# Macaron block with routed experts and an S4D convolution: two groups in one convolution, four banks for the first product, transposes in the output banks, Toeplitz transfers on SyncE, side work in pieces

## Chip, cores and metric

The kernel runs on one core of one Trainium2 chip. The metric is the time of one execution on the device in microseconds. A core has five engines with queues of their own: TensorE (PE; its weight loads are PEld), VectorE (DVE), ScalarE (ACT), GpSimd (POOL) and SyncE (SP), and 16 DMA engines that serve all queues.

## The reference

The input x is (16, 256, 128): 16 sequences of 256 tokens with 128 channels. Three layers are added to it in turn.

```python
x = x + 0.5 * ffn(layernorm(x))      # routed experts
x = x + s4d(layernorm(x))            # long convolution over time
x = x + 0.5 * ffn(layernorm(x))      # the same experts again

def ffn(x):                          # 8 experts, 128 -> 512 -> 128, the best 2 of each token
    gate = softmax(x @ Wg + bg)
    h = relu(x @ W1[e] + b1[e]); y = h @ W2[e] + b2[e]
    scores, idx = top_k(gate, 2)
    return sum(y[idx] * softmax(scores))

def s4d(x):                          # per channel d a kernel of 256 taps from 64 states
    kernel[d, k] = sum_n C*B_bar * exp(log_A_bar[d, n] * k)
    return causal_convolution(x, kernel) + D * x
```

## The kernel before

**Groups and blocks.** The 4096 tokens are 32 tiles of 128. Eight tiles, four sequences of two tiles each, are a group; there are G = 4 groups. Each group goes through the experts twice, so there are NQ = 8 passes q: q = 0 to 3 before the convolution, q = 4 to 7 after it. In a pass a router writes each token twice into the DRAM tensor `slot_x[q]`, sorted by expert, each expert's part rounded up to 128 slots. That makes NSB = 23 blocks of 128 slots per pass and 184 blocks in all; a block has one expert, whose number is read from `etab`.

**A block on the engines.** SP loads rows of two blocks at a time (`load_rows`, a pair; 12 pairs per pass) into `xs`. PE transposes them (`transpose_rows`) into one bank, ScalarE copies them to `xt` (`copy_rows`). PE makes 12 matmuls of 128 columns for the hidden layer (`hidden`; three products of high and low fp16 parts over four chunks); ScalarE applies ReLU and writes the high half (L566), VectorE the low half (`expert_hidden`, L795); PE makes 13 matmuls for the output (`output`); ScalarE scales them into `ysb` (L574), and GpSimd scatters them by an indirect DMA to `pair_y[q]` (`scatter_outputs`, L468). There are HRING = 3 hidden banks, YRING = 2 output banks, one bank for the transposes (XB) and two for all side work (MB); YS = 6 result buffers and XSR = 8 pairs of rows. PE's order is hidden(n+2), transposes of a pair whose first block is at most n+4, output(n), side work of place n.

**Side work.** Each other piece of work has a place, a number in blocks, in the tables MID, ROUTE, LAST and POWERS (L92 to L122). On each engine a `Side` object holds its pieces in order, and after block n `side.upto(n)` runs all whose place is at most n. All queues are in order, so a piece that waits holds the blocks behind it. Per pass q there are: the normalisation (statistics, `deviations`, `normalise`, `split` into fp16 parts in `xrow`), the router (`transposes`, `logits`, `route`, `prefix_counts`), 16 row scatters on GpSimd (L460), one every 0.7 blocks from ROUTE[q]["scatter"] on, run three blocks early, and, when the 23 blocks are through, two loads and combinations into `xa` (`load_outputs`, `combine`). For each group m, from place 27 + 28 m on, the combination, the norm, a reversal of time within a tile by matmul (`reverse`), and the convolution follow.

**Convolution.** Per channel the Toeplitz matrix is 128 x 512 fp16 (high and low part of two tiles of taps), read from the padded kernel `kern_d` in DRAM. `load_toeplitz(c)` brings 8 channels (1 MB) into slot c % 7 of `toep`, and waits for the convolution of chunk c - 7 (`s_cv`) when the slot was used. All 64 loads (16 per group) are issued by ScalarE's queue, the first seven at place 32.1. Per channel and group PE makes four matmuls of 16, 8, 4 and 8 columns (`conv`, L1080 to L1083); 32 channels fill a bank, which VectorE empties in four operations (`conv_output`). The taps themselves are made at the start by 64 exponentials on ScalarE and 64 multiply-adds on VectorE, in 16 steps of four (`kernel_powers`, `kernel_sums`), at places 0.5 to 26.

**Prologue.** SP loads x of group 0, the gate weights, W1 (2 MB), the last row of W1 to all partitions (2 MB), the gate bias once VectorE has subtracted (`s_wgsub`), W2, the other x. ScalarE's queue loads the S4D parameters and issues the fills of `slot_x` with an empty pattern `pad` (1.5 MB each; the last six at places 0.1 to 7.6). VectorE subtracts the last row from W1 (L883), makes route(0), the maxima of the weights for their scales, and the low parts (L923).

**What sets the order around the change:** the place tables, the ring sizes, and the in-order queues of SP (row loads, output loads, stores), of ScalarE (ReLU, copies, norms, Toeplitz issues) and of GpSimd.

## Time and profile before

| | us |
|---|---|
| median of 3 runs | 674.04 (673.14 to 676.81) |
| the profiled execution | 675.67 |
| its span (first to last instruction) | 673.9 |

| engine | busy us | share of the span |
|---|---|---|
| TensorE | 443.3 | 66% |
| VectorE | 378.6 | 56% |
| GpSimd | 319.2 | 47% |
| ScalarE | 306.7 | 46% |

The profile is of one execution. Line numbers are those of the kernel printed above. TensorE's matmuls overlap, so their spacing, not the duration of one, tells what they cost. The granted clock is a share of 2.4 GHz and was 0.857 over the whole. L1015 is the helper through which all matmuls go, L1029 and L1095 are transposes. "ACTq" and "SPq" are the sequencers of these engines while they wait or issue. The page shows 132.66 MB moved by DMA, 79.44 MB of them on ScalarE's queue.

### The profile page before, as it was taken

The numbers are of one execution on the slowest core, as the hardware profiler recorded it, in microseconds if no ns is written. First come the engines' busy times: TensorE is split into PE (matmuls) and PEld (weight loads), VectorE is DVE, ScalarE is ACT, GpSimd is POOL, SyncE is SP. The second block draws the span as 40 slices with busy tenths as digits, with TensorE's granted clock in tenths as the row PEclk, the third lists the DMA queues.
The fourth block names the chain that finished last, engine by engine and source line by source line (L and its number), as shares of the span: only waits on it lengthen the run. The fifth ranks groups of instructions, "written<-read, shape, count | busy, mean of one in ns | idle before, by whom it ended". The sixth has DMA issues, their size and how long they took to land.

```text
span 673.9 us, 19817 instructions
## 1 busy us (share of the span) xinstructions
PE 443.3 (66%) x7502; PEld 420.9 (62%) x7502; DVE 378.6 (56%) x1152; ACT 306.7 (46%) x694; POOL 319.2 (47%) x372
## 2 busy tenths in 40 slices
PE   0100268687271978679876969877789879854891
PEld 0100267576261977668876958866678769854891
DVE  8398579999380323677314794226883476620542
ACT  3005459598240521648222855125482357531671
POOL 3044014777774421335752427722357525575662
PEclk9999998678756978898988879978898889885996
DMA  8933058322429999811999515999149923312613
GB/s 304 316 94 89 11 224 337 99 75 67 128 86 347 308 381 383 285 45 54 352 379 381 168 40 165 382 381 344 53 127 344 370 60 110 108 54 76 177 54 114
DMA packets 132292, 132.66 MB, mean 197 GB/s; under 512 B 9318, under 2 KB 123110, under 8 KB 131177
## 3 DMA queue, kind: packets, MB, share of 16 engines
q10 hardware_dynamic: 68294, 79.44, 33.4%
q1 hardware_dynamic: 53924, 31.35, 16.6%
q0 software_dynamic: 9984, 20.60, 8.8%
q8 instruction: 65, 1.06, 0.7%
q14 instruction: 25, 0.20, 0.1%
HBM read 96.24 MB, written 35.12 MB: 195 GB/s over the span
## 4 chain that ended last, share of the span: by engine, by line
PE 30%; DVE 25%; issue 11%; DMA 9%; POOL 9%; ACT 8%; ACTq 6%; SPq 1%; POOLq 0%; DVEq 0%
PE bank L1015 28%; ACTq L505 6%; POOL slot_x L460 5%; POOL pair_y L468 4%; DVE hl L795 3%; DMA wg<-in_L_ffn_bg_dram 3%; DMA yg<-pair_y 2%; DVE st L692 2%; ACT hh L566 2%; PE bank L1095 2%; DMA toep<-kern_d 2%; ACT xn L515 1%; DMA pair_y<-ysb,xs 1%; DVE wparts L889 1%; DVE xa L803 1%
## 5 line engine op out<-in xcount | busy, mean ns | idle before, releaser
L468 POOL DMA_INDIRECT pair_y<-ysb,xs x184 | 180.8, 983 | 258.7 <-ACT ysb L574 225.1
L795 DVE SCALAR_TENSOR_TENSOR hl<-bank,hh 128x512 f16<-128x512 f32 x184 | 125.9, 688 | 224.3 <-ACT hh L566 223.4
L1015 PE MATMUL bank<-w2h,hh 128*128 x736 | 154.6, 240 | 58.5 <-DVE hl L795 57.7
L1015 PE MATMUL bank<-xt,w1h 128*128 128x128 f16 x1472 | 167.1, 240 | 28.4 <-ACT xt L560 16.0
L566 ACT ACTIVATE hh<-bank 128x512 f16<-128x512 f32 x184 | 109.7, 596 | 147.7 <-PE bank L1015 104.4
L1015 PE MATMUL bank<-w2l,hh 128*128 x736 | 154.6, 240 | 2.2 <-issue 2.2
L1015 PE MATMUL bank<-xt,w1l 128*128 128x128 f16 x736 | 154.5, 240 | 1.6 <-issue 1.6
L1015 PE MATMUL bank<-w2h,hl 128*128 x736 | 154.6, 240 | 0.4 <-issue 0.4
L1015 PEld LDWEIGHTS bank<-xt,w1h 128*128 x1472 | 126.9, 108 | 37.6 <-ACT xt L560 26.3
L460 POOL DMA_INDIRECT slot_x<-xrow,slots x128 | 126.0, 984 | 38.6 <-issue 29.4
L1015 PEld LDWEIGHTS bank<-w2h,hh 128*128 128x128 f16 x736 | 80.2, 109 | 65.2 <-DVE hl L795 64.0
L574 ACT ACTIVATE ysb<-bank,xs 128x128 f32<-128x128 f32 x184 | 67.6, 368 | 70.5 <-PE bank L1015 57.4
L1015 PEld LDWEIGHTS bank<-w2l,hh 128*128 128x128 f16 x736 | 80.5, 109 | 3.1 <-issue 3.1
L1015 PEld LDWEIGHTS bank<-xt,w1l 128*128 x736 | 80.4, 109 | 0.8 <-issue 0.8
L1015 PEld LDWEIGHTS bank<-w2h,hl 128*128 128x128 f16 x736 | 80.2, 109 | 0.0
L1015 PE MATMUL bank<-xrow,toep 128*128 128x8 f16 (+2 forms) x2048 | 65.2, 180 | 7.6 <-issue 7.0
L515 ACT ACTIVATE xn<-xa,nmr,rstd 128x128 f32<-128x128 f32 x96 | 41.4, 485 | 62.4 <-DVE nmr L709 54.5
L1015 PEld LDWEIGHTS bank<-xrow,toep 128*128 128x128 f16 x2048 | 62.8, 99 | 8.3 <-issue 7.7
L1095 PE MATMUL bank<-ident,xs 128*127 128x128 f16 x368 | 42.9, 245 | 21.4 <-DMA xs<-slot_x 14.3
L560 ACT ACTIVATE xt<-bank 127x512 f16<-127x512 f16 x96 | 55.4, 577 | 2.2 <-PE bank L1095 2.2
L1095 PEld LDWEIGHTS bank<-ident,xs 128*127 128x127 f16 x368 | 34.4, 160 | 23.7 <-DMA xs<-slot_x 15.2
L1029 PE MATMUL bank<-ident,xrow 128*127 128x128 f16 x128 | 14.6, 267 | 45.3 <-DVE xrow L723 43.0
(161 smaller groups left out, 473.5 us busy)
## 6 DMA issues: line engine op xcount, KB each, us to landing
toep<-kern_d ACTq DMA_DIRECT2D x64, 1024.0 KB, 11.7
slot_x<-pad ACTq DMA_DIRECT2D x8, 1495.0 KB, 7.8
xs<-slot_x SPq DMA_DIRECT2D x88, 130.0 KB, 2.9
yg<-pair_y SPq DMA_DIRECT2D x32, 256.0 KB
toep<-in_L_ffn_W_dram SPq DMA_DIRECT2D x2, 2048.0 KB, 21.2
pair_y<-ysb,xs POOLq DMA_INDIRECT x184
xa<-in_L_attn_x_dram SPq DMA_DIRECT2D x4, 512.0 KB, 4.9
slot_x<-xrow,slots POOLq DMA_INDIRECT x128
```

Of the source, the lines that this page charges most:

```text
L460: pool.indirect_dma_start(out=slot_x[q], out_offset=bass.IndirectOffsetOnAxis(ap=slots[:, q % 2, k, i:i + 1].bitcast(U32), axis=0), in_=xr ...
L468: pool.indirect_dma_start(out=pair_y[n // NSB], out_offset=bass.IndirectOffsetOnAxis(ap=target, axis=0), in_=ysb[:, n % YS, :], in_offset= ...
L505: act.dma_start(toep[:, slot * TC:(slot + 1) * TC, :], src[:, b * TC:(b + 1) * TC, :]).then_inc(s_toep[slot], 16)
L515: A.activation(xn[:, m % XN, :], xa[:, g * TG + i, :], ACT.Identity, scale=rstd[:, i:i + 1], bias=nmr[:, i:i + 1]).then_inc(s_xn, 1)
L560: A.activation(dst, src, ACT.Copy).then_inc(s_xtc, 1)
L566: A.activation(hh[:, n % HRING, :], HB[n % HRING][:, :], ACT.Relu).then_inc(s_relu, 1)
L574: A.activation(ysb[:, n % YS, :], YB[n % YRING][:, 0:D], ACT.Copy, scale=weight).then_inc(s_ya, 1)
L692: ins = V.bn_stats(st6[:, i, :], xa[:, g * TG + i, :])
L795: V.scalar_tensor_tensor(hl[:, n % HRING, :], HB[n % HRING][:, :], 0.0, hh[:, n % HRING, :], ALU.max, ALU.subtract).then_inc(s_hl, 1)
L1015: return nc.tensor.matmul(o, lhsT=a, rhs=b, start=start, stop=stop)
L1029: last = nc.tensor.transpose(b[:, h, s, :], xhl[g][:, 4 * u + h, s, 0:CH], ident16[:, :])
L1095: last = nc.tensor.transpose(xb[0:CH, a, s, :], xsf[:, np % XSR, a, s * D:s * D + CH], ident16[:, :])
```

## The change

1. **Convolution of two groups at once.** A Toeplitz matrix serves groups 2m and 2m+1: 16 tiles are columns of one matmul, high and low parts accumulate in the same columns. Per channel there are six matmuls (16, 16, 16, 8, 8, 8 columns). VectorE empties a bank in two operations. Combination places are 32, 50, 82 and 96; a pair's convolution begins at MID[2m+1]["end"] (58.9 and 104.9) and takes 0.2 blocks per chunk. The routers of passes 4 to 7 start at 66.9, 73.3, 112.9 and 119.3.
2. **Toeplitz transfers** have 4 channels (0.5 MB), 18 slots, 32 chunks per pair, and are issued by SP; so are all eight fills. Row loads are issued two blocks earlier.
3. **Banks.** The transposes go into unused columns of the output banks; the hidden layer has four banks, and PE and ScalarE run it three blocks ahead. PE waits for the copy of a pair's transposes before the same bank's next output.
4. **Side work** is cut into more pieces; VectorE takes at most two per block unless one is a block late, ScalarE runs its side work two steps later in its own count. The powers are 32 steps of two from place 6 on, 1.2 apart. Row scatters come every 0.5 blocks, passes 5 and 7 five blocks later.
5. **Prologue.** Gate weights, bias and last row load first, on ScalarE's queue; the difference of W1 is made by GpSimd before its first row scatters; group 1's statistics and deviations move in, S4D rates and weights move out to place 3.

```diff
-TC = 8
+TC = 4
 TCHUNKS = D // TC
-TRING = 7
-XSR, XTR, HRING, YRING, YS, YG, XN = 8, 3, 3, 2, 6, 2, 4
+TRING = 18
+XSR, XTR, HRING, YRING, YS, YG, XN = 8, 3, 4, 2, 6, 2, 4
+AHEAD = HRING - 1
 EW, EBITS = 8, 3
 WORDS = -(-NSB // EW)
-KCH = 4
+KCH = 2
+KRING, KSUMS = 4, 4
...
+for m in range(0, G, 2):
+    NORMS += [("conv", m), ("conv", m + 1), ("router", G + m), ("router", G + m + 1)]
...
+STEP = [-2, -1]
+for _n in range(BLOCKS):
+    if len(STEP) < NQ * PAIRS and first_block(len(STEP)) <= _n + AHEAD + 2:
+        STEP.append(_n)
+PAIR_AT = {n: np for np, n in enumerate(STEP)}
...
-    def upto(self, block):
-        while self.at is not None and self.at <= block:
+    def upto(self, block, most=None):
+        n = 0
+        while self.at is not None and self.at <= block and (most is None or n < most or self.at <= block - 1):
             self.at = next(self.pieces, None)
+            n += 1
...
+CONV_STEP = 0.2
+MID = [conv_places(at) for at in (32, 50, 82, 96)]
+CONV = [MID[2 * m + 1]["end"] for m in range(G // 2)]
+ROUTE = [router_places(at) for at in (-20, -8, 5, 18)]
+for at in CONV:
+    end = at + TCHUNKS * CONV_STEP + TO_DVE + 0.1
+    ROUTE += [router_places(end), router_places(end + 6.4)]
+for at in (ROUTE[5], ROUTE[7]):
+    at["scatter"] += 5
 LAST = [{"comb": (G + m + 1) * NSB + 4} for m in range(G)]
-POWERS = {"at": 0.5, "step": 1.6}
+RATES = 3
+POWERS = {"at": 6, "step": 1.2}
 KERNEL = POWERS["at"] + KCHUNKS * POWERS["step"] + 2
-SCALES = max(KERNEL + 0.1, ROUTE[G - 1]["route"] + 1)
...
-        HB, YB, XB, MB = bank[0:HRING], bank[3:5], bank[5], bank[6:8]
-        xb = XB[:, 0:2 * P].bitcast(F16).rearrange("p (a s t) -> p a s t", a=2, s=2)
+        HB, YB, MB = bank[0:HRING], bank[4:6], bank[6:8]
+        xb = [YB[n % YRING][:, D:D + 2 * P].bitcast(F16).rearrange("p (a s t) -> p a s t", a=2, s=2) for n in range(YRING)]
...
+            def load_toeplitz(c):
+                b, slot = c % TCHUNKS, c % TRING
+                if c >= TRING:
+                    sp.wait_ge(s_cv, c - TRING + 1)
+                src = bass.AP(kern_d.tensor, 2, [[2, P], [2 * KPAD, P], [1, 2 * LENGTH]])
+                sp.dma_start(toep[:, slot * TC:(slot + 1) * TC, :], src[:, b * TC:(b + 1) * TC, :]).then_inc(s_toep[slot], 16)
...
+                sp.wait_ge(s_kst, 16)
+                sp.wait_ge(s_wready, 2 * HC)
+                for q in range(NQ):
+                    sp.wait_ge(s_fill[q], 16)
+                for c in range(TRING):
+                    yield KERNEL + 2 + 0.55 * c
+                    load_toeplitz(c)
+                for c in range(TRING, G // 2 * TCHUNKS):
+                    m, i = divmod(c - TRING, TCHUNKS)
+                    at = CONV[m] + i * CONV_STEP + 0.5
+                    yield max(at, CONV[0] + 12 + c - TCHUNKS) if c >= TCHUNKS and m == 0 else at
+                    load_toeplitz(c)
+
+            def fills_side():
+                for q in range(2, NQ):
+                    yield 3 + (q - 2) * 2
+                    fill(q)
...
-            sp.dma_start(wg1[:, :], wg).then_inc(s_wg, 16)
-            sp.dma_start(wgb[:, :], wg[D - 1:D, :].to_broadcast([P, E])).then_inc(s_wg, 16)
+            load_x(1)
             sp.dma_start(w1st.rearrange("p (e h) -> p e h", e=E), w1.rearrange("e c h -> c e h")).then_inc(s_w1, 16)
             sp.dma_start(w1b.rearrange("p (e h) -> p e h", e=E),
                          w1[:, D - 1:D, :].rearrange("e a h -> a e h").to_broadcast([P, E, HID])).then_inc(s_w1b, 16)
-            sp.wait_ge(s_wgsub, 1)
-            sp.dma_start(wg1[CH:P, :], bg.rearrange("(a e) -> a e", a=1)).then_inc(s_bg, 16)
+            sp.wait_ge(s_pad, 1)
+            fill(0)
             sp.dma_start(w2st.rearrange("p (j c) -> p j c", c=D),
                          w2.rearrange("e (k p) c -> p (e k) c", k=HC)).then_inc(s_w2, 16)
-            load_x(1)
-            sp.wait_ge(s_w1sub, 1)
+            sp.wait_ge(s_w1, 16)
             sp.dma_start(w1st[CH:P, :], b1.rearrange("(a e) h -> a (e h)", a=1)).then_inc(s_b1, 16)
+            fill(1)
...
-                side.upto(first_block(np) - 7)
+                side.upto(first_block(np) - 9)
...
+            pool.wait_ge(s_w1, 16)
+            pool.wait_ge(s_w1b, 16)
+            PL.tensor_tensor(w1st[0:CH, :], w1st[0:CH, :], w1b[0:CH, :], ALU.subtract).then_inc(s_w1sub, 1)
+            pool.wait_ge(s_w1sub, 1)
...
+            act.dma_start(wg1[0:CH, :], wg[0:CH, :]).then_inc(s_wg, 16)
+            act.dma_start(wg1[CH:P, :], bg.rearrange("(a e) -> a e", a=1)).then_inc(s_wg, 16)
+            act.dma_start(wgb[0:CH, :], wg[D - 1:D, :].to_broadcast([CH, E])).then_inc(s_wg, 16)
...
+                if STEP[np] >= 0:
+                    act.wait_ge(s_y, STEP[np] + 1)
...
+            for n in range(BLOCKS + AHEAD):
+                if n < BLOCKS:
+                    relu(n)
+                if n >= AHEAD:
+                    output(n - AHEAD)
+                    if n - AHEAD in PAIR_AT:
+                        copy_rows(PAIR_AT[n - AHEAD])
+                side.upto(n - 2)
...
-                link(V.tensor_copy(part, bk[:, 0, :, :]))
-                V.tensor_tensor(part, part, bk[:, 1, :, :], ALU.add).then_inc(s_cve, 1)
+                scale = kinv[:, b * CB:(b + 1) * CB].rearrange("p (a c) -> p a c", a=1).to_broadcast([P, 2 * TG, CB])
+                V.tensor_tensor(part, MB[b % 2][:, :].rearrange("p (t c) -> p t c", t=2 * TG), scale, ALU.mult).then_inc(s_cve, 1)
                 dve.wait_ge(s_cve, n + 1)
-                scale = kinv[:, b * CB:(b + 1) * CB].rearrange("p (a c) -> p a c", a=1).to_broadcast([P, TG, CB])
-                link(V.tensor_tensor(part, part, scale, ALU.mult))
-                dst = xa[:, m * TG:(m + 1) * TG, b * CB:(b + 1) * CB]
+                dst = xa[:, 2 * m * TG:2 * (m + 1) * TG, b * CB:(b + 1) * CB]
                 link(V.tensor_tensor(dst, dst, part, ALU.add))
...
                 expert_hidden(n)
-                side.upto(n)
+                side.upto(n - 1, 2)
...
-                    both = xhl[m][:, :, :, d].rearrange("p t s -> p s t")
-                    mm(bk[:, :, :, c], th0, both, True, False)
-                    mm(bk[:, :, 1::2, c], th1, xhl[m][:, 0::2, :, d].rearrange("p t s -> p s t"), False, False)
-                    mm(bk[:, 0, 1::2, c], tl1, xhl[m][:, 0::2, 0, d], False, False)
-                    last = mm(bk[:, 0, :, c], tl0, xhl[m][:, :, 0, d], False, True)
+                    high, low = xpair[m][:, :, 0, d], xpair[m][:, :, 1, d]
+                    all_tiles, second = bk[:, :, d % CB], bk[:, 1::2, d % CB]
+                    mm(all_tiles, th0, high, True, False)
+                    mm(all_tiles, th0, low, False, False)
+                    mm(all_tiles, tl0, high, False, False)
+                    mm(second, th1, high[:, 0::2], False, False)
+                    mm(second, th1, low[:, 0::2], False, False)
+                    last = mm(second, tl1, high[:, 0::2], False, True)
...
-                if n + 2 < BLOCKS:
-                    hidden(n + 2)
-                if loaded < NQ * PAIRS and first_block(loaded) <= n + 4:
-                    transpose_rows(loaded)
-                    loaded += 1
+                if n + AHEAD < BLOCKS:
+                    hidden(n + AHEAD)
+                if n >= YRING:
+                    pe.wait_ge(s_ya, n - YRING + 1)
+                if n in PAIR_AT:
+                    transpose_rows(PAIR_AT[n])
+                if n - YRING in PAIR_AT:
+                    pe.wait_ge(s_xtc, PAIR_AT[n - YRING] + 1)
...
```

## Rows read from the trace of the kernel before

**Rows 1.** Busy time of each engine, page part 1 (share of span, instructions).

```profile
PE 443.3 (66%) x7502; PEld 420.9 (62%) x7502; DVE 378.6 (56%) x1152; ACT 306.7 (46%) x694; POOL 319.2 (47%) x372
```

**Rows 2.** ReLUs (L566) in stretches: us, ACT busy (count), clock, DMA share, GB/s.

```profile
85.00:144.00 59.00, 10.80 (x18) 0.77 0.52 197
144.00:201.00 57.00, 9.10 (x16) 0.77 0.33 95
201.00:225.00 24.00, 2.98 (x6) 0.70 1.01 343
225.00:272.00 47.00, 6.84 (x12) 0.89 1.03 355
272.00:318.00 46.00, 10.27 (x18) 0.85 0.38 118
318.00:367.00 49.00, 6.57 (x11) 0.88 1.04 358
507.00:545.00 38.00, 5.97 (x10) 0.91 0.94 320
545.00:603.00 58.00, 14.86 (x25) 0.88 0.30 85
603.00:621.00 18.00, 1.20 (x2) 0.54 0.29 82
621.00:661.00 40.00, 13.74 (x23) 0.99 0.35 103
```

**Rows 3.** Chain of waits, 640 to 650: start us, us, what.

```profile
642.68 2.80 PE bank L1015 x50
645.48 0.24 PE bank L1095 x4
```

**Rows 4.** Timeline of PE from 225 us: start, us, engine, line, operation.

```profile
227.91 1.97 PE L1015 MATMUL bank<-xrow,toep 128*128 128x16 f16 x64
```

**Rows 5.** Timeline of ScalarE, 194 to 222 us.

```profile
201.55 16.59 ACTq L505 DMA_DIRECT2D toep<-kern_d  x6
```

**Rows 6.** Line L505, the Toeplitz issues: min/median/max ns.

```profile
L505 ACTq DMA_DIRECT2D toep<-kern_d x64: 366/2788/4782, 201.1 to 528.6; - x64
```

**Rows 7.** DMA issues, page part 6: count, size, us to landing.

```profile
toep<-kern_d ACTq DMA_DIRECT2D x64, 1024.0 KB, 11.7
```

**Rows 8.** Line L336, the row loads, in 318 to 367 us.

```profile
DMA to landing us min/median/max: 6.2/6.3/6.3
```

**Rows 9.** Chain of waits, 157 to 159 us and 611 to 616 us.

```profile
157.09 0.96 POOL slot_x L460
158.35 0.96 POOL pair_y L468
...
611.20 2.26 DMA slot_x<-xrow,slots
613.65 2.20 DMA xs<-slot_x
```

**Rows 10.** Chain of waits from 7 us to the first blocks.

```profile
7.75 19.43 DMA wg<-in_L_ffn_bg_dram
...
28.10 4.42 DVE toep L883
...
68.50 1.21 DVE yg L917
...
74.80 0.89 ACT xn L515 x2
```

**Rows 11.** Timeline of GpSimd, 35 to 42 us, idle time in brackets.

```profile
39.59 0.19 POOL L458 COPY xrow<-tail 128x8 int32<-128x8 int32 x1 [30.51 <-DVE tail L782]
```

**Rows 12.** Timeline of VectorE, 168 to 186 us.

```profile
182.35 0.75 DVE L802 SCALAR_TENSOR_TENSOR xa<-yg,wsc,xa 128x512 f32<-128x512 f32 x1 [11.21 <-DMA yg<-pair_y]
```

**Rows 13.** VectorE groups by form: count, busy us, mean ns, idle before.

```profile
L795 DVE SCALAR_TENSOR_TENSOR hl<-bank,hh 128x512 f16<-128x512 f32 x184 | 125.9, 688 | 224.3 <-ACT hh L566 223.4
L810 DVE COPY cvt<-bank 128x256 f32<-128x256 f32 x16 | 6.7, 417 | 5.5 <-PE bank L1015 5.5
```

229 lines of the change are left out of this document (98 added, 131 removed).

## The prediction

> **What bounds the kernel now.** I read the busy shares first [rows 1]: PE 66%, VectorE 56%, ScalarE 46%, GpSimd 47%. No engine bounds the whole, so the stages had to be priced one by one. The table of stretches [rows 2] does that: it counts the ReLUs, one per block of 128 slots, and gives clock and DMA rate. Two readings of PE give the floor. In the last stretch two blocks take 50 matmuls in 2.80 us and four transposes in 0.24 us [rows 3]: 3.04 us, 1.52 us per block at the full 2.4 GHz (granted clock 0.99 in 621:661). 64 convolution matmuls take 1.97 us [rows 4], 0.030 us each, though they have 4 to 16 columns.
>
> Each stretch less 1.52 us per ReLU is its excess (a few ReLUs stand in two stretches). The stretches fall in four kinds:
> - Opening, 85:144 and 144:201: 31.6 + 32.7 = 64 us.
> - First Toeplitz loads, 201:225: 14.9 us. ScalarE's sequencer stands 16.6 us in six DMA issues [rows 5]; no ReLU runs meanwhile.
> - Convolutions, four stretches at 320 to 368 GB/s, the third like the first two: 28.8 + 32.3 + 30.3 + 22.8 = 114 us. 16 transfers of 1.049 MB at 355 GB/s need 47.3 us, and the stretch 225:272 is 47 us. PE would need 12 x 1.52 + 512 x 0.030 = 33.6 us. The DMA rate ends last, and ScalarE carries it to PE: 64 issues with a median of 2.79 us [rows 6] stand in front of its ReLUs.
> - Side work (norms, routing, combining), 272:318, two alike between 367 and 507, and 545:603. First and last have an excess of 18.6 and 20.0 over 18 and 25 blocks; I take 19 for each, 75 us over about 80 blocks, and 15.0 us of 603:621, where PE waits for rows.
>
> **The change part by part,** against the span of 673.9 us.
>
> *Toeplitz and convolution.* Two groups are convolved with one pass over the matrices: 64 transfers of 1.049 MB [rows 7] become 64 of 0.524 MB, 33.5 MB less. Per channel and pair 6 matmuls stand for 8, so 1536 for 2048, all under 17 columns: 46 us for 61 at 0.030. A pair's convolution has 32 chunks in 6.4 blocks: 32 x 24 x 0.030 = 23 us plus 9.7 us of blocks, 33 us. The ring holds 18 chunks, so 14 are fetched inside it: 7.3 MB, 21 us at 355 GB/s, hidden. What is late next is PE: excess 2 x 23 = 46 instead of 114, **-68 us** (ends -40, where every chunk still waits for its transfer, and -75).
>
> *Issues on SyncE.* ScalarE loses its 64 issues; the stall of 201:225 goes, **-15 us** (0 to -16.6). The issues now stand before row loads on SP, and eight pool fills move there too. Row loads land in 6.2 us beside Toeplitz traffic today, on another queue [rows 8], and 2.2 us without it (613.65 in [rows 9]); Toeplitz transfers take 11.7 us [rows 7]. Rows are requested 9 blocks ahead and transposed 5 ahead (7 and 4 before): 4 blocks of cover, 6 us at the clean pace, 20 in a convolution. The 18 first chunks are 9.4 MB, 27 us over about ten blocks, so I book **+5 us** there (0 to 25). SP's waits for the convolution (s_cv), for the stored kernel and for all fills have row and output loads queued behind them, and PE's transposes wait for those; the same four blocks cover them.
>
> *Prologue.* The gate bias landed 19.43 us after its issue, because SP's queue held the weights; then 1 us of gate parts and the difference L883 of 4.42 us put route(0) at 32.5 [rows 10]. Bias and gate now go first on ScalarE's queue and the difference goes to GpSimd. What is late next is the chain of norm, split, transposes and copy, to which group 1's statistics are added in front of route(0); it was over before the bias landed at 27.2, and I estimate its end at 23.5: -9. Later the kernel weights leave VectorE and a deviation chain of like length enters. From the last bias (69.7) to the first xn at 74.80 [rows 10] VectorE made norm 1's statistics; these 5.1 us go but for a handoff: -4. Sum **-13 us** (ends -5, if w2's transfer or the three small gate loads, which VectorE now awaits before its first statistics, end later, and -16). The difference on GpSimd: not below VectorE's 4.4; above, I allow 15 us. GpSimd is idle for 30.5 us until 39.59 [rows 11], so 15 from about 22 still ends before its cover does. Behind its wait for the weights stand group 0's row scatters; without the cover they slip by what is over, and the first blocks with them.
> The Trainium skill (GPSIMD Engine Reference, Engine selection) puts elementwise work with two inputs on VectorE, as GpSimd is about 2x slower; by it the step takes some 9 us (an estimate), and no row here shows the operation. By the rule alone the move is a loss of 4.4 us of engine time; by the trace it is hidden. The sum stays.
>
> *Scatters.* GpSimd starts an indirect DMA every 1.26 us [rows 9] (157.09 and 158.35), and two row scatters per block (step 0.5, before 0.7) make 3.8 us per block. A window of 16 is 8 blocks, 24 x 1.26 = 30.2 us. Places decide what it costs. Group 7's window ended 4 to 5 blocks ahead of its need, and PE stood: excess 15.0, the scatter's landing 2.26 and the row load's 2.20 at its end [rows 9]. Now windows 4 and 6 end at GpSimd's blocks 86 and 132, while PE transposes their rows at steps 87 and 133: no margin. Each costs 30.2 + 4.5 - 8 x 1.52 = 22.5 us, less up to 7.5 of side work beside it: 15 to 22.5, I take 18, twice: +36. Windows 5 and 7 have margin, but only six result buffers decouple them: 30.2 - 6 x 1.26 = 22.7 against 12.2: 0 to 10.5, I take 5 each: +10. The 15.0 goes. **+31 us** (12 to 51).
>
> *Opening.* 64 kernel powers over 38 blocks instead of 26, starting at block 6; the first combination at place 32 instead of 27, where VectorE waited 11.2 us for its outputs [rows 12]; the scatter windows apart instead of back to back. The 11.2 goes, and 4 of the rest: **-15 us** (0 to -30).
>
> *Side work.* Each convolution block needs two VectorE operations of 512 elements, 8 x 2 x 0.69 = 11 us, for 16 x 4 x 0.42 = 27 us [rows 13]; pieces are split and held to two per block, the fourth bank lets hidden(n+3) run ahead. The evictions' 16 us lie in the DMA-bound stretches; half of them at most were visible: **-8 us** (0 to -30). Transposes in output banks put copy and eviction on one bank, and PE now waits at block n for the copy of n-2: one block and a hidden stage of cover, over 2 us; behind that wait stand output(n) and all of PE's later work, behind ScalarE's new wait for output(n) its next ReLU. I book nothing (0 to +5, a few tenths in some blocks). Combination 3 moves to place 96, five blocks after its last block and inside window 5, as combination 0 stood before: **+5 us** (0 to 11).
>
> Sum: -68 - 15 + 5 - 13 + 31 - 15 - 8 + 5 = -78, a span of 596 us. The profiled run took 1.8 us beyond its span and lies 1.6 us above the median; the two cancel: **596 us**.
>
> **The rivals.**
> - *Side work and scatters hide each other*, 555 us. Side work gives its full 30 (22 more) and the windows cost 12 (19 less). For it: side work is 75 us of excess on no engine's own account [rows 1, 2], so cutting the detours could give much of it back; against: one late piece still stops the low half of a block and with it PE. Chance 0.21.
> - *GpSimd takes back more*, 639 us: windows +20, opening nothing (+15), prologue -5 (+8). For it: the chain of waits already runs on GpSimd at 157 and up to 611 [rows 9]; against: windows 4 and 6 then have to hide nothing at all. 0.16.
> - *The convolution stays bound by transfers*, so its change does half of what it says: SP waits in order for scatters and for the convolution before it issues the next chunk, each of the 64 chunks then takes 0.524 / 0.355 = 1.48 us, a pair 47 instead of 33 us: 596 + 28 = 624 us. 0.10.
> - *Row loads stuck behind Toeplitz loads*, slower: 688 us. A row load behind full Toeplitz transfers lands after 11.7 + 2.8 = 14.5 us, 8.4 more than the 6.1 us of cover. About 18 pairs are loaded between Toeplitz chunks; if 11 of them pay, +92. It decides from blocks faster than 3.6 us on, with the queue full. Against: chunks are half the size and one to two per block. 0.06.
> The Trainium skill (DMA: Bandwidth & Descriptors, Queues, rings and completion order) says that an engine takes turns between queues but consumes one queue's descriptors in order; [rows 7, 8] agree with the first half, 6.2 against 11.7 us on two queues. By the second half the last rival is the rule, in the stretches where the queue is full.
>
> **How the numbers follow.** The forecast has 0.47; its own range is 578 to 618. The range for 8 in 10 takes in most of the first three rivals: 552 to 642 us. Half a per cent, 3.4 us, is about what this measurement can tell from no change. Faster has the first four cases' 0.94 less 0.01 for ends not seen, 0.93; the last rival gives slower 0.05 and its milder end 0.01 to same, which is 0.02.
>
> **What would show it.** Right: Toeplitz bytes 33.5 MB less, convolution stretches of about 33 us with PE without gaps; no ScalarE DMA issue in a chain; first ReLU near 73; PE waiting 10 us or more for row loads at blocks 92 and 138, none at 161; 1.48 us or less between chunks not felt. Wrong: row loads landing after 12 us with PE behind them, or convolution stretches at 350 GB/s, or a GpSimd difference that ends after route(0).

## The result and the profile after

The changed kernel takes 647.0 us (median of four runs, 640.1 to 658.0), the kernel before 675.0 in the same comparison; the ratio is 0.951, with a 95% interval of 0.944 to 0.958. Ratios in this document are of the fast runs alone, those within 1.5% of their kernel's fastest (here 640.1 and 643.7 us, at a clock of 0.858 and 0.864; the slow ones, 650.3 and 658.0 us, had 0.869 and 0.863). The kernel is faster, by 28 us by the medians and 33 by the ratio, where the forecast had 78. The median lies outside the range given (552 to 642 us). The profiled execution took 643.7 us, its span is 641.9 us, and the working below goes by that span.

The busy time of each engine in the changed kernel, which answers to [rows 1], and the shares of the chain of waits by engine:

```profile
PE 412.1 (64%) x6990; PEld 392.3 (61%) x6990; DVE 368.6 (57%) x1103; ACT 308.1 (48%) x694; POOL 325.2 (51%) x373
...
PE 30%; DVE 29%; POOL 13%; issue 10%; ACT 9%; DMA 8%; SPq 1%; ACTq 0%; POOLq 0%; DVEq 0%
...
toep<-kern_d SPq DMA_DIRECT2D x64, 512.0 KB, 7.2
```

PE lost 31 us of busy time, the queue of ScalarE is out of the chain, and a Toeplitz transfer lands in 7.2 us, for 11.7 in [rows 7]. Still no engine is above two thirds, so the stages must be read again. The stretches that matter, as in [rows 2] but of all work (us, then busy us and count of PE, PEld, DVE, ACT and POOL, granted clock, DMA share, GB/s): first convolution, the side work after it, scatter window 4, then the same three of the second pair.

```profile
258.00:303.00 45.00, 40.77 (x956) 40.19 (x954) 10.12 (x17) 9.33 (x20) 6.83 (x8) 0.77 0.69 228
303.00:336.00 33.00, 26.03 (x383) 24.63 (x380) 26.12 (x106) 21.78 (x50) 11.49 (x12) 0.84 0.78 232
336.00:377.00 41.00, 17.86 (x270) 16.83 (x271) 26.21 (x104) 13.77 (x36) 24.60 (x28) 0.73 0.26 80
...
417.00:462.00 45.00, 41.39 (x1011) 40.77 (x1009) 10.84 (x16) 11.41 (x25) 13.27 (x14) 0.85 0.63 206
462.00:497.00 35.00, 26.43 (x391) 25.21 (x388) 29.15 (x111) 22.17 (x51) 11.44 (x12) 0.85 0.32 90
497.00:537.00 40.00, 15.84 (x269) 15.05 (x270) 15.92 (x64) 10.87 (x27) 23.90 (x28) 0.73 0.19 59
```

In the convolutions PE is busy 41 of 45 us at 206 to 228 GB/s: the transfers no longer bound them (320 to 368 GB/s before). In the scatter windows PE is busy 16 to 18 of 40 us and VectorE and ScalarE have room too. GpSimd has none: 23 indirect DMAs start between 340.8 and 369.9 us, 1.26 to 1.64 us apart, and the chain of waits of window 4 (338 to 382 us) runs on them, for 52% of it:

```profile
by line: POOL slot_x L507 33.4%; issue 18.7%; POOL pair_y L515 18.1%; PE bank L1046 9.7%; DMA slot_x<-xrows,slots 5.2%; DMA xs<-slot_x 5.0%; POOL xrows L505 2.3%; PE bank L1129 1.5%; ACT hh L613 1.4%; DVE hl L828 1.3%; ACT xrows L585 1.2%; 
```

What PE waits for, over the whole span (us in total, times, longest us), and VectorE at the combinations:

```profile
PE bank L1129 <- DMA xs<-slot_x: 44.5, 3, 22.9
PE bank L1046 <- ACT xt L607: 33.8, 13, 6.4
PE bank L1046 <- DVE hl L828: 16.2, 12, 7.4
...
DVE xa L836 <- DMA yg<-pair_y: 34.1, 7, 10.6
```

The opening, from the chain of waits (start us, us, what):

```profile
1.73 11.00 DMA wgb<-in_L_ffn_Wg_dram
...
21.64 8.65 DVE xrows L751
```

The second of these lines is one cast; the ones beside it take 0.3 us. GpSimd's difference of W1 runs beside it (timeline of GpSimd; idle time in brackets):

```profile
21.30 8.84 POOL L528 TENSOR_TENSOR toep<-toep 127x4096 f32<-127x4096 f32 x1 [12.21 <-DMA toep<-in_L_ffn_W_dram]
```

To compare kernels I use one number per block: when ScalarE starts to copy block n's output (line 574 before, 621 after). These are read from the traces of the kernels below (us from the start of the span):

```
block   before  after  e1     e2     e3     e4     e5     e7     e8     e10    e15    e17
1        91.7   92.0   83.4   91.7   98.5   91.3   83.4   85.9   88.6   92.6   83.0   84.0
31      201.3  178.7  170.1  175.5  184.7  178.4  167.1  172.0  192.1  178.5  166.7  167.7
45      264.8  216.4  207.8  216.1  222.9  216.0  207.7  210.5  238.3  217.0  207.2  208.3
53      289.8  245.4  236.9  244.8  246.2  244.6  231.3  239.2  260.2  246.1  232.5  231.3
58      307.4  254.8  247.7  255.6  256.3  255.1  241.7  250.2  279.0  256.6  243.0  242.0
60      310.9  258.6  251.5  259.4  260.1  258.9  245.5  254.0  284.4  261.1  269.8  245.8
67      330.5  302.6  293.1  303.1  304.9  304.5  292.6  297.6  327.3  325.5  292.5  293.3
79      378.4  336.3  326.9  335.5  338.6  334.1  322.5  330.0  360.6  357.3  322.8  323.3
83      385.7  344.7  335.2  343.9  347.0  344.2  330.7  338.4  374.0  365.7  328.8  331.5
87      401.6  376.7  366.9  371.9  379.7  368.9  351.7  357.1  391.1  397.7  347.8  352.4
99      445.1  405.9  396.3  402.1  408.7  405.1  389.2  386.0  429.4  426.8  395.0  374.3
107     472.1  426.0  420.6  421.8  428.6  431.2  414.7  406.0  459.1  452.8  440.0  401.6
113     489.3  462.1  457.3  458.5  464.7  462.3  445.6  442.9  494.5  507.5  452.4  442.0
125     528.9  497.4  493.1  494.3  500.9  494.1  477.7  478.6  531.1  541.6  484.6  472.7
129     538.9  505.9  501.5  502.7  509.4  502.3  487.7  487.1  544.6  550.0  491.2  485.1
133     552.9  537.2  532.8  530.3  541.0  527.1  505.8  502.8  552.9  581.7  508.5  506.2
183     659.9  627.4  624.5  621.5  632.0  616.9  598.2  592.9  665.3  672.9  606.2  593.8
```

Before and after: nothing is gained by block 1; 22.9 us between blocks 1 and 31, and by block 60 the gain is 52.3. It is 27.9 at block 67, behind the first convolution of two groups, 41.0 at block 83, 24.9 at block 87, behind window 4, 46.1 at block 107, 15.7 at block 133, behind the second convolution and window 6, and 32.5 at the end. The schedules put their convolutions at different blocks (from 36 on every 28 before, two at 60 and 107 after), so only sums can be set against each other, not stretch against stretch.

### The profile page after: what moved, and what is told of

Its sections match the earlier page's. It is cut to its first block, busy times and chain, and to the rows that moved or that the text cites. A ratio compares the mean times of both kernels' runs of the same rounds, so it can differ in the third digit from the quotient of the medians.

```text
span 641.9 us, 18605 instructions
## 1 busy us (share of the span) xinstructions
PE 412.1 (64%) x6990; PEld 392.3 (61%) x6990; DVE 368.6 (57%) x1103; ACT 308.1 (48%) x694; POOL 325.2 (51%) x373
## 4 chain that ended last, share of the span: by engine, by line
PE 30%; DVE 29%; POOL 13%; issue 10%; ACT 9%; DMA 8%; SPq 1%; ACTq 0%; POOLq 0%; DVEq 0%
PE bank L1046 27%; POOL slot_x L507 6%; POOL pair_y L515 6%; DVE hl L828 5%; DMA yg<-pair_y 3%; DVE st L718 2%; ACT xn L560 2%; DVE xrows L751 2%; PE bank L1129 2%; ACT hh L613 2%; DMA wgb<-in_L_ffn_Wg_dram 2%; DVE toep L875 2%; DVE wparts L917 1%; ACT xg L570 1%; ACT toep L592 1%
## 5 line engine op out<-in xcount | busy, mean ns | idle before, releaser
L1046 PE MATMUL bank<-xt,w1h 128*128 128x128 f16 x1472 | 160.7, 234 | 38.2 <-ACT xt L607 33.8
L1046 PE MATMUL bank<-w2h,hh 128*128 x736 | 147.9, 233 | 25.6 <-DVE hl L828 15.7
L1046 PEld LDWEIGHTS bank<-xt,w1h 128*128 x1472 | 122.8, 105 | 48.0 <-ACT xt L607 36.4
L1046 PE MATMUL bank<-xt,w1l 128*128 128x128 f16 x736 | 148.9, 234 | 1.5 <-issue 1.5
L1046 PE MATMUL bank<-w2l,hh 128*128 x736 | 146.9, 233 | 1.5 <-issue 1.5
L1046 PE MATMUL bank<-w2h,hl 128*128 x736 | 147.4, 233 | 0.0
L507 POOL DMA_INDIRECT slot_x<-xrows,slots x128 | 125.2, 978 | 38.5 <-issue 29.3
L1046 PEld LDWEIGHTS bank<-w2h,hh 128*128 128x128 f16 x736 | 78.2, 106 | 29.7 <-DVE hl L828 18.7
L1129 PE MATMUL bank<-ident,xs 128*127 128x128 f16 x368 | 42.8, 245 | 45.7 <-DMA xs<-slot_x 44.5
L1060 PE MATMUL bank<-ident,xrows 128*127 128x128 f16 x128 | 15.7, 269 | 64.2 <-DVE xrows L752 61.0
L1060 PEld LDWEIGHTS bank<-ident,xrows 128*127 128x127 f16 x128 | 12.2, 174 | 67.3 <-issue 54.8
L1046 PE MATMUL bank<-xrows,toep 128*128 128x16 f16 (+1 forms) x1536 | 49.6, 188 | 3.1 <-issue 3.1
```

The lines of the kernel that those rows point to most:

```text
L507: pool.indirect_dma_start(out=slot_x[q], out_offset=bass.IndirectOffsetOnAxis(ap=slots[:, q % 2, k, i:i + 1].bitcast(U32), axis=0), in_=xr ...
L1046: return nc.tensor.matmul(o, lhsT=a, rhs=b, start=start, stop=stop)
L1060: last = nc.tensor.transpose(b[:, h, s, :], xhl[g][:, 4 * u + h, s, 0:CH], ident16[:, :])
L1129: last = nc.tensor.transpose(xb[STEP[np] % YRING][0:CH, a, s, :], xsf[:, np % XSR, a, s * D:s * D + CH], ident16[:, :])
```

## The experiments

All are the changed kernel with the edit shown, but for e12 to e14, which start from the kernel before, and e15 to e17, which start from e5. Edits are abridged. Where an interval is given the kernel was timed in three rounds; the others are one profiled execution, and are read by the block table.

### The opening

**e1, two things of the opening undone:**

```diff
-act.dma_start(wgb[0:CH, :], wg[D - 1:D, :].to_broadcast([CH, E])).then_inc(s_wg, 16)
+act.dma_start(wgb[:, :], wg[D - 1:D, :].to_broadcast([P, E])).then_inc(s_wg, 16)
...
-PL.tensor_tensor(w1st[0:CH, :], w1st[0:CH, :], w1b[0:CH, :], ALU.subtract).then_inc(s_w1sub, 1)
+V.tensor_tensor(...)   # the same, in weight_maxima(2)
```

> The changed kernel with two things of its opening undone: the difference of the first weights is taken on VectorE ahead of the third maximum, not on GpSimd at 21.3 us, and the last row of the gate weights is read into 128 partitions, not 127. Theory (the opening lost its 13 us to two new waits: VectorE idle 5.3 us for that read, and a VectorE cast held for 8.65 us by GpSimd's 8.84 us difference): the cast takes 0.3 us, the first ReLU comes near 76 us instead of 84.1, and the time falls by about 8 us to 636 (635 to 640), since all later work moves with it. Rival (the maxima wait for the weights' loads all the same): the first ReLU stays at 82 or later and the time within 2 us of 643.7.

639.6 us, ratio 0.943 (0.938 to 0.949), an interval that overlaps the changed kernel's. The first ReLU starts at 75.9 us (84.1 without the edit), as foretold. The 8.6 us gained by block 1 are 9.6 at block 99, 5.4 at block 107 and 2.9 at the end: in the second convolution and the side work ahead of it, blocks 99 to 107 take 24.3 us instead of 20.1. The theory is right on the opening; "all later work moves with it" is wrong.

**e6, the gate read alone:**

```diff
-act.dma_start(wgb[0:CH, :], wg[D - 1:D, :].to_broadcast([CH, E])).then_inc(s_wg, 16)
+act.dma_start(wgb[:, :], wg[D - 1:D, :].to_broadcast([P, E])).then_inc(s_wg, 16)
```

> The changed kernel with the last row of the gate weights read into 128 partitions instead of 127; the difference of the first weights stays on GpSimd. Theory (127 partitions make the read take 11.0 us, and any VectorE instruction is held while GpSimd's difference runs): the read takes under 6 us, VectorE does 5.3 us more of its work before 21.3 us, then one instruction of whatever kind is again held for some 8.7 us; first ReLU near 78.8 us. Rival (the read is late because the loads of the inputs are ahead of it, whatever its partitions): the read again takes 11 to 17 us and the first ReLU stays at 84 or later.

633.6 us in its one run. VectorE's first use of the gate row comes at 7.6 us, without idle time before it, for 12.8 after 5.3 us idle. First ReLU at 77.1, block 1 at 83.8 us: 8.2 of e1's 8.6 us come of the read alone. GpSimd's difference stays (from 19.09 us, for 8.81 us), and another VectorE instruction is held in the cast's place. The chain of waits of e6, and of e3 below, whose gate read of 127 partitions took yet longer:

```profile
21.69 6.31 DVE eq L762
```

```profile
1.73 17.37 DMA wgb<-in_L_ffn_Wg_dram
...
22.91 8.74 DVE nv L729
```

A cast of 128x256, a comparison of 128x64 and a scalar operation of 128x8 were held for 8.6, 6.3 and 8.7 us, each until 0.03 to 0.15 us after GpSimd's difference ended (30.14, 27.91 and 31.63 us). In e6 statistics of one SBUF input and operations on PSUM between 19.1 and 21.7 us went by meanwhile. So it is not a slower VectorE but one instruction that gets nothing until the other engine is through. The Trainium skill (SBUF — State Buffer, SBUF: two separate sides) says just that: VectorE and GpSimd have a port pair in common, taken by one instruction until it ends, on VectorE's side by operations that use both ports or read two SBUF inputs. These traces agree. It is hardly better to have the subtraction on VectorE, though, where it takes 4.43 us of its own: e1 is ahead of e6 by 1.2 us at the first ReLU and by 0.4 us at block 1. On the read, DMA: Bandwidth & Descriptors (Why a DMA increments its semaphore by 16 and not by 1) of the Trainium skill says that 127 partitions put everything on one DMA engine; the runs agree in the direction: 8.3 to 17.4 us in the nine kernels here with 127 partitions, and landed before VectorE asked for it at 7.6 us with 128.

The changed kernel's times spread over 18 us, and this read varies by 9 between kernels. The five versions of it that read 128 partitions and were timed in rounds (e1, e5, e15, e16, e17) spread over 1.6 to 7.7 us, the four with 127 (the changed kernel, e2, e3, e4) over 6.7 to 18. That the read is a cause of the spread was not tested.

### The two scatter windows

**e7, 8 of the 24 scatters of windows 4 and 6 left out:**

```diff
+if q in (4, 6) and k == 1:
+    return
 pool.indirect_dma_start(out=slot_x[q], ...)
```

> The changed kernel without the row scatters of the second choice in groups 4 and 6: 8 of 16 scatters are left out in each of the two windows. Theory (GpSimd bounds these windows: 1.26 us for each scatter that stands ahead of the first rows): 8 times 1.26 is 10.1 us less in each, the wait for rows falls from 22.9 to about 13 us, and the kernel comes out near 622 to 626. Rival (the wait is the latency of choice, scatter and load after the late routing, not GpSimd's rate): the waits fall by less than 4 us each and the kernel stays above 635.

The second choice of these groups never reaches the experts, so the output is not the reference's. The one run takes 609.2 us; 6 us of the gain are an opening that happened to be quicker (the gate read took 8.3 us). All waits of PE for rows:

```profile
PE bank L1136 <- DMA xs<-slot_x: 10.5, 2, 7.3
```

Blocks 83 to 87 take 18.7 us instead of 32.0, blocks 129 to 133 15.7 instead of 31.3. Eight scatters bought 13.3 and 15.6 us, more than 8 x 1.26 = 10.1 and more than the theory had: GpSimd's rate bounds the windows, and each scatter there costs at least its full pitch. What the rest of the gain is was not tested.

**e2, row scatters first:**

```diff
-XSR, XTR, HRING, YRING, YS, YG, XN = 8, 3, 4, 2, 6, 2, 4
+XSR, XTR, HRING, YRING, YS, YG, XN = 8, 3, 4, 2, 10, 2, 4
+for at in (ROUTE[4], ROUTE[6]):
+    at["scatter_step"] = 0.25
```

> The changed kernel with the row scatters of groups 4 and 6 at 0.25 block apart instead of 0.5, and a ring of 10 output tiles instead of 6, so that GpSimd does the row scatters first and the output scatters afterwards. Theory (in these two windows GpSimd is what bounds: 16 row and about 9 output scatters of 1.26 us stand between the choice and the first rows, and TensorE waits 22.9 us for rows at the end): some 4 to 6 output scatters fall behind the row scatters in each window, the two waits for rows drop by 5 to 8 us each, and the time falls by 10 to 15 us, to 628 to 634. Rival (what is put behind comes back: the output ring fills, ScalarE waits for it and the hidden products with it): the waits for rows shrink but waits for the output ring grow as much, time within 3 us of 643.7.

640.7 us, ratio 0.950 (0.946 to 0.954): no different from the changed kernel by these intervals. In its profile the longest wait for rows is 19.2 us for 22.9, and blocks 83 to 87 and 129 to 133 gain 4.0 and 3.7 us. The size of the effect was put too high, and part of it comes back: VectorE's waits for outputs rise from 34.1 to 39.5 us.

**e4, quicker pieces of the convolution:**

```diff
-CONV_STEP = 0.2
+CONV_STEP = 0.1
```

> The changed kernel with the 32 pieces of a convolution at 0.1 block apart instead of 0.2, so that each fills some 3 blocks instead of 7. Theory (the convolution is work of TensorE by itself, about 23 us more than the blocks beside it, and what is lost beyond is clock and small waits; GpSimd gains 3 blocks ahead of its row scatters): the stretch from its first to its last piece is near 33 us for the same work, and the waits for rows at the end of windows 4 and 6 fall by about 4 us each, time 632 to 638. Rival (the Toeplitz loads bound it: 14 of 32 tiles must be loaded while the pieces run, 7 MB): TensorE waits for tiles for 5 us or more in each convolution, time 644 to 655.

633.4 us, ratio 0.935 (0.930 to 0.941), in the range of the theory. The convolutions do not get shorter: blocks 58 to 67 take 49.4 us for 47.8. The gain is at the windows, where the routing behind the convolution starts three blocks earlier: 83 to 87 falls by 7.3 us, 129 to 133 by 6.5. Blocks 99 to 107 give 6.0 us of it back (26.1 for 20.1), and VectorE's waits for outputs rise from 34.1 to 46.6 us. The longest wait for rows is 17.6 us.

### The convolution

**e10, more products for the same result:** for every channel the six products are made once for each group.

```diff
-mm(all_tiles, th0, high, True, False)   # six products, 16 or 8 columns
+for g in (slice(0, TG), slice(TG, 2 * TG)):   # twelve, 8 or 4 columns
+    mm(all_tiles[:, g], th0, high[:, g], True, False)
```

> The changed kernel with the six products of a channel made for each of the two groups apart (12 products of 8 or 4 columns instead of 6 of 16 or 8, the same Toeplitz tiles and banks). Theory (a product in the convolution costs 31 ns whatever its columns, as in both traces): 768 more products, 23.8 us more for each convolution's stretch, time near 690 (683 to 697). Rival (the cost goes by columns, or the convolution is bound by its tiles' transfers, so that more products have cover): the stretches grow by under 8 us each, time 644 to 660.

689.0 us. Blocks 58 to 67 take 68.9 us (47.8), 104 to 113 69.9 (45.2): 21.1 and 24.7 us for 768 more products each, 27 and 32 ns a product. They cost by their number, hardly by columns, and no transfers cover them. The stretch of the first convolution:

```profile
261.00:326.00 65.00, 61.86 (x1686) 61.20 (x1684) 11.49 (x23) 8.86 (x19) 6.71 (x7) 0.54 0.52 152
```

**The clock in the convolutions.** In the changed kernel's first convolution (258 to 303 us) I took the spacing of matmul starts apart by kind and granted clock:

```
                 clock 1.0 (2.4 GHz)        clock 0.5 (1.2 GHz)       gaps over 0.3 us
convolution      534 x 31 ns = 16.6 us      210 x 32 ns =  6.7 us
expert blocks     99 x 57 ns =  5.6 us      108 x 106 ns = 11.4 us     4.7 us in all
```

The products of the convolution keep their 31 ns at either clock: 23.3 us, the 23 of the forecast. The blocks among them do not. While PE works through these short products (busy 41 of 45 us), the granted clock falls to 0.5 four times, and it stands at 0.54 of full in e10's longer row of them. Half of 11.4 us and the 4.7 us of gaps are what the forecast lacks here: 10.4 us. In the second (417 to 462 us) it is half of 7.8 and 4.1 us, 8.0 us in all. In e10's second convolution (439 to 507 us), with as many products as in its first, the clock stands at 0.63.

**e15, quicker still,** against e5 (below):

```diff
-CONV_STEP = 0.1
-MID = [conv_places(at) for at in (32, 50, 82, 96)]
+CONV_STEP = 0.05
+MID = [conv_places(at) for at in (32, 49, 82, 95)]
```

> The version with all four edits and more lead before windows 4 and 6: 0.05 block between pieces of a convolution instead of 0.1, and the combinations of groups 1 and 3 one block earlier. Theory (each block gained before the first rows' block gives GpSimd about 1.3 us more of room, and there are 2.6 more): each of the two waits for rows falls from 13 to about 9 us, time 605 to 611 against 614. Rival (pieces this dense outrun the Toeplitz loads, 14 of 32 being loaded while the pieces run, or the earlier combinations wait for their outputs): what the windows gain is lost in the convolutions, time 613 to 622.

623.8 us, ratio 0.923 (0.918 to 0.927), 9.6 us slower than e5. The theory's part came: blocks 83 to 87 take 19.0 us for 21.0, and the longest wait for rows is 7.2. The rival won, and the time is longer still than its 613 to 622. Group 3's combination, one block earlier, waits longer for its outputs, and blocks 79 to 99 take 72.2 us for 66.7; later group 5's does the same. Blocks 99 to 113 take 57.4 for 56.4, so that the denser pieces did not shorten the convolution.

### SyncE, ScalarE and the Toeplitz loads

**e3, Toeplitz loads behind the output loads:**

```diff
-yield KERNEL + 2 + 0.55 * c
+yield KERNEL + 5 + 0.4 * c
```

> The changed kernel with the first 18 Toeplitz loads at places 51.4 to 58.2 on SyncE's list instead of 48.4 to 57.8, so that the output loads of the second group stand ahead of all of them. Theory (VectorE's 10.6 us wait for that group's outputs near 233 us is the loads' queueing behind Toeplitz loads, and TensorE waits with it): the wait falls to under 3 us and the time by 4 to 8 us, to 636 to 640. Rival (the wait has cover, or the convolution then waits for its own tiles): the wait goes, the convolution's start waits as much, time within 2 us of 643.7.

643.9 us (four runs, 636.0 to 648.1), ratio 0.944 (0.939 to 0.949): the time alone can't tell the two theories apart. The profile, of the run of 648.1 us, says more. Its opening is 6.5 us late (the gate read above), but blocks 45 to 53 take 23.3 us for 29.0. The chain of the changed kernel shows what was in front of the combination, and VectorE's waits there in e3 what is left:

```profile
221.41 2.30 DMA kern_d<-kpad
225.29 8.13 DMA yg<-pair_y
```

```profile
DVE xa L836 <- DMA yg<-pair_y: 4.9, 1, 4.9
```

The wait falls from 10.6 to 4.9 us, not to the 3 foretold, and the stretch by as much: 5.7 us of it were output loads beside Toeplitz loads. The later kernels with these places (e5, e16, e17) have 4.6 to 5.2 us of this wait.

**e11, the same loads on ScalarE's queue:**

```diff
-sp.dma_start(toep[:, slot * TC:(slot + 1) * TC, :], ...)     # in SyncE's list
+act.dma_start(toep[:, slot * TC:(slot + 1) * TC, :], ...)    # in ScalarE's list
```

> The changed kernel with the Toeplitz loads, still 512 KB each, issued by ScalarE instead of SyncE. Theory (the issue itself is what ScalarE lost before: SyncE spends 0.36 to 1.7 us on each, 19 us for 23 of them between 223 and 262 us): the stretch from block 45 to 67 takes 8 to 15 us more, ReLU and output copies wait behind issues, time 652 to 662. Rival (small loads at their places have cover on ScalarE, and the output and row loads on SyncE come sooner without them): the wait for the second group's outputs goes, time 636 to 645.

645.4 us, and between blocks 1 and 183 no stretch differs from the changed kernel's by more than 2 us. Both theories missed: ScalarE has room for 64 small issues at their places, and the output loads wait all the same (the second group's 7.3 and 2.7 us, for 10.6):

```profile
DVE xa L839 <- DMA yg<-pair_y: 34.4, 9, 9.9
```

So which engine issues is worth nothing here. What ended the 16.6 us of issuing in [rows 5] must be what e11 keeps of the change, loads of half the size that are spread over places; which of the two it is was not tested. The Trainium skill (DMA: Bandwidth & Descriptors, Issuing engines are not separate DMA queues) has it that the issuing engine only saves the sequencer's time, as all transfers share the same 16 DMA engines; 34.1 and 34.4 us of waiting for outputs agree.

### The fourth bank and the pieces

**e8, three banks:** `HRING` 3 in the changed kernel. **e9, no limit on pieces:** `side.upto(n - 1)` on VectorE. **e12, the bank alone:** the kernel before with `HRING = 4`, row transposes in the output banks and PE three blocks ahead.

```diff
-XSR, XTR, HRING, YRING, YS, YG, XN = 8, 3, 4, 2, 6, 2, 4    # e8
+XSR, XTR, HRING, YRING, YS, YG, XN = 8, 3, 3, 2, 6, 2, 4
...
-side.upto(n - 1, 2)    # e9, VectorE
+side.upto(n - 1)
...
-HB, YB, XB, MB = bank[0:HRING], bank[3:5], bank[5], bank[6:8]    # e12, with HRING = 4
+HB, YB, MB = bank[0:HRING], bank[4:6], bank[6:8]
```

> The changed kernel with three banks for the first product instead of four, so that TensorE runs two blocks ahead and not three. Theory (the fourth bank gives most of what was gained between the first and the 31st block, 22.9 us): that stretch takes 97 to 107 us instead of 86.7, the rest of the kernel 0 to 10 us more. Rival (the gain there is that of the side work in pieces and of the exponentials' four buffers): the stretch takes 86 to 91 us and the kernel 643 to 650.

> The changed kernel with no limit of two pieces of side work for each block on VectorE: what is due runs at once. Theory (the limit keeps VectorE's work for the next block from standing behind a long run of side pieces): the stretches with much routing, from the first to the 31st block and after each convolution, become longer, 3 to 10 us in all. Rival (the limit moves nothing, since the three blocks ahead cover a run of pieces): every stretch within 1 us, time 640 to 646.

> The kernel before with one part of the change alone: four banks for the first product with the row transposes in the output banks, and TensorE three blocks ahead. Theory (the fourth bank was under-priced: taking it from the changed kernel cost 37 us, 17 of them between the first and the 31st block): the stretch between these blocks falls from 109.6 to 90 to 95 us and the time to 640 to 655. Rival (it pays only beside the shorter pieces of side work and the new places): the stretch stays over 100 us and the time at 665 to 678.

e8: 680.6 us; blocks 1 to 31 take 103.5 us for 86.7, 31 to 45 8.5 more. e9: 641.9 us. Blocks 99 to 107 take 3.9 us more, blocks 1 to 31 1.5 and 129 to 133 2.3 less: in sum the limit of two pieces brings nothing. e12: 676.1 us, ratio 0.999 (0.997 to 1.002), and nearly every block at its old time: the bank alone does nothing either. Taken from one schedule it costs 37 us, given to the other it brings none. Neither edit is of the bank by itself: both move how far PE runs ahead with it, and e12 and e14 also run VectorE's side work a block later in its own count.

**e13 and e14,** the kernel before with three banks and with four, its 60 sums on VectorE made 32 columns wide:

```diff
-V.scalar_tensor_tensor(ksums[:, n, :], kexp[i % 2][:, n, :], w, ksums[:, n, :], ALU.mult, ALU.add)
+V.scalar_tensor_tensor(ksums[:, n, 0:32], kexp[i % 2][:, n, 0:32], w, ksums[:, n, 0:32], ALU.mult, ALU.add)
```

> The kernel before with the 60 sums of the convolution's kernel on VectorE made over 32 of 256 columns (their work is left out in part, so that the output is not the reference's). Theory (VectorE, 82% busy between the first and the 31st block, bounds that stretch; the sums are 24.9 us of it): the stretch falls from 109.6 us to 92 to 100 us with three banks. Rival (another chain bounds it: ScalarE's powers, issues and waits between engines): it stays over 104 us.

> The same light sums in the kernel before with the fourth bank. Theory (once VectorE has room, looking three blocks ahead hides its side work): the stretch from the first to the 31st block falls a further 5 to 12 us below that of three banks with light sums, where with full sums it fell by nothing. Rival (the fourth bank is worth nothing in this schedule, whatever VectorE does): within 2 us of three banks with light sums.

666.1 and 670.5 us. Blocks 1 to 31 take 104.9 and 104.4 us, for 109.6: 4.7 us for the sums, nothing for the bank. Both theories fell. The chain of e13 from 92 to 196 us names the engine:

```profile
by line: POOL slot_x L460 35.8%; issue 22.0%; POOL pair_y L468 21.3%; DMA slot_x<-xrow,slots 3.4%; POOL xrow L458 2.1%; DVE hl L795 1.9%; DVE ksums L843 1.4%; DVE xrow L723 1.3%; DVE xrow L722 1.1%; DVE ksums L845 1.1%; DVE st L692 0.8%; AC
```

57% of it are scatters (26% in the kernel before, from 92 to 201 us, and 37% in e12). The same view of the changed kernel over the same blocks has VectorE, PE and ScalarE in front:

```profile
by line: DVE hl L828 15.2%; issue 10.2%; PE bank L1046 9.8%; DVE toep L875 8.1%; ACT hh L613 5.3%; ACT xn L560 5.2%; ACT toep L592 4.6%; DVE st L718 3.6%; ACT xg L570 3.3%; ACT ysb L621 1.8%; PE bank L1060 1.6%; DVE mv L721 1.5%; DVE nt L73
```

In e8, which has the new places and three banks, PE (20.5%) and `hl` on VectorE (9.7%) lead this chain, and no scatter is among its first dozen lines. This fits a reading in which the wider places take the chain off GpSimd and the bank then pays. Which of the moved places does it was not tested.

### Together, and what comes back

**e5, the edits of e1 to e4 together:**

```diff
+CONV_STEP = 0.1; YS = 10; ROUTE[4], ROUTE[6]: scatter_step 0.25
+yield KERNEL + 5 + 0.4 * c
+wgb read into [P, E]; the difference of w1 in weight_maxima(2)
```

> The changed kernel with the four edits of the first runs together: the opening's two undone, row scatters first in windows 4 and 6 with 10 output tiles, Toeplitz loads from place 51.4, and 0.1 block between pieces of a convolution. Theory (the four losses lie in different stretches and add): 8.6 us in the opening, some 6 at the second group's output loads, 12 by the quicker pieces (about 6 at each wait for rows) and a further 4 to 8 by the row scatters first: 610 to 618 against 643.7. Rival (they overlap, since quicker pieces and earlier row scatters shorten the same two waits for rows, and what comes earlier in the opening meets the same limit later, as the 8.6 us of the opening were 2.9 by the end): 622 to 630.

614.2 us, ratio 0.911 (0.905 to 0.917), the middle of the theory's range. The waits of PE for rows and of VectorE for outputs at group 5:

```profile
PE bank L1130 <- DMA xs<-slot_x: 28.0, 4, 13.2
...
DVE xa L834 <- DMA yg<-pair_y: 14.4, 2, 14.2
```

With row scatters first the output scatters come later, and the wait turns up at the combinations. **e16** puts the last combinations of groups 4 to 6 six blocks later, **e17** also group 3's from place 96 to 98.

```diff
-LAST = [{"comb": (G + m + 1) * NSB + 4} for m in range(G)]
+LAST = [{"comb": (G + m + 1) * NSB + (10 if m < G - 1 else 4)} for m in range(G)]
...
-MID = [conv_places(at) for at in (32, 50, 82, 96)]    # e17 only
+MID = [conv_places(at) for at in (32, 50, 82, 98)]
```

> The version with all four edits, and the last combinations of groups 4, 5 and 6 six blocks later (groups 4 to 6 of the second pass are only stored afterwards). Theory (VectorE stands at group 5's combination for 14.2 us and TensorE behind it for 11.1, only because GpSimd has not yet scattered the outputs): that wait goes, and the time falls by 7 to 11 us, to 603 to 607. Rival (GpSimd's backlog is met elsewhere, by the ring of output tiles or the next rows): under 3 us, 611 to 616.

> The same, with the combination of group 3 at place 98 instead of 96 as well. Theory (its wait of 10.9 us, 7.7 of TensorE, shrinks by two blocks' time, and the two blocks less of lead before window 6 cost 1.3 us each there): 2 to 5 us below the one without it, 599 to 604. Rival (the second convolution and window 6 come as much later): within 2 us of it or above.

611.4 us, ratio 0.904 (0.900 to 0.908), and 609.7, ratio 0.902 (0.898 to 0.907). In e16 the wait goes (blocks 137 to 145 take 13.8 us for 25.2) and more than that comes back at blocks 145 to 156 (32.6 for 17.7), 3.8 us less behind them: the rival. In e17 blocks 95 to 99 take 6.1 us for e16's 22.3 and blocks 99 to 113 67.7 for 56.7, 1.6 us in all: the rival again. e17 is the fastest kernel of the study, 66.7 us below the one before. What GpSimd is behind by is met at one place or the next.

## Why the prediction was wrong

The direction, the mechanism of the convolution (PE bounds it, no longer the transfers) and the places of the waits for rows were right. The sum came out 46 us too low (596.0 for a span of 641.9), and three terms make up 52 us, of which the smaller ones give some back:

- **Prologue, -13: measured 0** (+13). The small gate loads were named as a risk and given no price; one of them took 11.0 us, and e6 gives 8.2 of the 13 us back by mending it alone. The other step that failed is "by the trace it is hidden". GpSimd's difference took 8.84 us, near the estimate of some 9 us from the Trainium skill (GPSIMD Engine Reference, Engine selection), and GpSimd did have room for it. But the cover was asked of GpSimd alone [rows 11], and not of VectorE, whose cast was held for 8.65 us; so the move did not take the 4.42 us of [rows 10] off VectorE. By e1 the two together cost 8.6 us, and the first ReLU comes at 75.9 without them, for the 73 foretold. The rest is at the end of the prologue: the first ReLU came 2.3 us earlier (86.4 to 84.1), and that was used up by block 1. The first output now comes behind four blocks of the first product and not three (1.3 us), and PE then waits 0.95 us for a copy of row transposes.
- **Scatters, windows 4 and 6 at 18 each: measured 28.2 and 27.6** (+20; blocks 79 to 87 and 125 to 133, less 8 x 1.52 us). Forecast were 22.5 us less what side work hides. The side work beside them hid none of it, and the windows cost 5 to 6 us over the upper end; the clock (granted 0.73, for the full clock of the 1.52 us) and the routing ahead of the scatters are in these stretches too, and their shares were not taken apart. The stall before group 7 went as expected.
- **Convolution, -68: measured -49** (+19; blocks 60 to 67 and 104 to 113, in which all but 31 of its 1536 products lie, take 44.0 and 45.2 us, an excess of 33.4 + 31.5 = 65 for 46). The products cost what was forecast. The blocks between them were priced at 1.52 us each, a pace read at the full clock [rows 3], while a good half of the time of their matmuls ran at 1.2 GHz, and 4 to 5 us of gaps in each were left out: 10.4 and 8.0 us by the table above. "PE without gaps" was nearly so.

The smaller ones:

- **Issues on SyncE, -15:** the stall went, but e11 shows that SyncE has no part in it. The cause given was wrong, and no stretch of the new schedule shows the size by itself.
- **Row loads beside the first Toeplitz loads, +5:** about 6, paid by output loads and not by row loads (e3).
- **Opening, -15:** blocks 1 to 31 gained 22.9, 8 more. The limit of two pieces has no part in that (e9), the bank has one only together with the new places (e8, e12), and the forecast's account had it under side work.
- **Side work, -8:** priced from evictions in the convolutions; no stretch shows it by itself. Put at nothing was PE's new wait for the copy of the transposes, now in the output banks. The first product's waits for these copies went from 16.0 us (longest 3.1) to 33.8 us (longest 6.4). Their price at the end of the kernel was not tested; e12, with the same banks, has 31.3 us of them and the time of the kernel before.
- **Windows 5 and 7, 5 each:** blocks 87 to 95 and 133 to 145 take 14.4 and 21.1 us, an excess of 2.2 and 2.9: 5 less together.
- **Combination 3, +5:** 8.7 us (blocks 95 to 99 take 14.8 for 4 x 1.52), inside its bounds.

Together the terms that have a stretch come to 44 of the 46 us. The issues' -15, the side work's -8 and the old stall's -15 have none, so this sum can't show that each of them came as booked.

Of the rivals the second comes nearest, by its first part: windows dearer by 20, a prologue with little in it, 639 us. Its other part, an opening that gains nothing, did not come, so that its time is near the measured one partly by luck. The transfers did not bind (228 GB/s), and PE's three waits for row loads (44.5 us) leave out the time of the first Toeplitz transfers: they end at 138, 375 and 535 us. The two of 10 us or more, 18.4 and 22.9 us, came at steps 87 and 133, where the rows of blocks 92 and 138 are transposed, and none came before group 7's, as was written down.

## What to carry over

When work moves to another engine, ask who is held by it as well as who does it: here 8.8 us on an idle GpSimd took 8.65 us of VectorE, which had 4.4 us to win. A pace read at the full clock is a floor and not an average: divide it by the granted clock that rows of such a mixture show. And when one engine's total is the limit of a stretch (312 indirect DMAs at 1.26 us), removing one wait moves the backlog to the next: count the gain at the end of the kernel, not at the wait.
